# A four-layer graph network on one core: statistics and sums tile by tile inside the projections

### Which function is being tuned?

```python
h = relu(layernorm(x)); x = x + L0(h)   # attention, 4 heads: out[src] += softmax(...) * h[dst]
h = relu(layernorm(x)); x = x + L1(h)   # two GCN convolutions
h = relu(layernorm(x)); x = x + L2(h)   # messages x[src] * (edge_attr_64 @ W_edge), batch norm, residual
h = relu(layernorm(x)); x = x + L3(h)   # three steps of edge network and node network

# L1, twice (with W1, b1, then W2, b2); every node also has an edge to itself of weight 1
out  = segment_sum((t @ W)[src] * dinv[src] * w * dinv[dst], dst) + b
t    = 0.9 * out + 0.1 * t
# L2
h = relu(agg @ W_rel + b_rel + x @ W_root)
h = (h - mean) * rsqrt(var + eps) * gamma + beta      # over the nodes
return h + x @ W_res
# L3, per step: m = layer_norm(relu([e, n[src], n[dst]] @ W1e + b1e)) @ W2e ; agg = segment_sum(m, dst)
#               n = layer_norm(relu([n, agg] @ W1n + b1n)) @ W2n + b2n
```

### Which lines change?

In the layers' projections l1a, l2in and l3in the sum of the residual, its statistics and the projection become one pass (`streamed`): per step u, VectorE prepares tile u, aggregates tile u-1, takes statistics of tile u, and draws tile u-8. The square root and the reciprocal go chunk by chunk (`chunk_root`, `norm_chunk`). Per-tile instructions take the place of instructions on five tiles. ScalarE makes both `KEEP` and the staged tile in l1a. The mixes take their statistics five tiles behind the staging, in the same pass.

In the GCN, `draw_scaled` writes the scaled product into `ACC` itself, so `ACC` is not cleared and the own term is not added later. The factor 0.9 goes into `DINV9` and the biases; 0.1 times the residual and the bias are added in the first 28 units of the gather stages (`residual`), and the batch norm's beta in units 3 to 7 of l2. The output goes out in five DMAs. `KP` is 208, so POOL scatters 192 columns, and both scatters use 128 lanes, with three lanes that write to spare rows behind the lists.

```diff
-KP = 224
+KP = 208
...
+        lanes_value = BT[:, HW * EC:(HW + 1) * EC]
+        lanes_of = {"dst": BT[:, 10 * EC:11 * EC].bitcast(I32), "src": BT[:, 11 * EC:12 * EC].bitcast(I32)}
+        lanes_record = BT[:, 12 * EC:12 * EC + 2 * CH * REC].rearrange("p (s j c) -> p s j c", s=2, c=REC)
...
             for k in range(KP, EC):
                 pool.indirect_dma_start(
-                    by_src, bass.IndirectOffsetOnAxis(ap=place_of["src"][:, k:k + 1], axis=0),
-                    value[:, k:k + 1], None).then_inc(pairs_out[(k - KP) // CH % 2], 16)
+                    to_src, bass.IndirectOffsetOnAxis(ap=lanes_of["src"][:, k:k + 1], axis=0),
+                    lanes_value[:, k:k + 1], None).then_inc(pairs_out[(k - KP) // CH % 2], 16)
...
-                            by_dst, bass.IndirectOffsetOnAxis(ap=place_of["dst"][:, k:k + 1], axis=0),
-                            record[:, r, j, :], None).then_inc(scattered[r], 16)
+                            to_dst, bass.IndirectOffsetOnAxis(ap=lanes_of["dst"][:, k:k + 1], axis=0),
+                            lanes_record[:, r, j, :], None).then_inc(scattered[r], 16)
...
-            sp.wait_ge(finished, LAST)
-            sp.dma_start(out.rearrange("(t p) n -> p t n", p=P),
-                         X[:, :].rearrange("p (t n) -> p t n", t=T)).then_inc(out_done, 16)
+            for c in range(CHUNKS):
+                sp.wait_ge(drawn, T * (len(PHASES) - 1) + (c + 1) * CT)
+                sp.dma_start(out[c * CT * P:(c + 1) * CT * P, :].rearrange("(t p) n -> p t n", p=P),
+                             X[:, c * CT * D:(c + 1) * CT * D].rearrange("p (t n) -> p t n", t=CT)).then_inc(out_done, 16)
...
+                def chunk_root(c):
+                    act.wait_ge(chunk_moments, c0 + c + 1)
+                    act.activation(SD[:, c * CT:(c + 1) * CT],
+                                   MV[:, :].rearrange("p (t c) -> p t c", c=2)[:, c * CT:(c + 1) * CT, 1], ACT.Sqrt,
+                                   bias=EPSC[0:P, :]).then_inc(chunk_rooted, 1)
...
+                        if name in CHUNKED and t % CT == 0:
+                            act.wait_ge(chunk_ready, c0 + t // CT + 1)
...
+                        if name in CHUNKED and t % CT == CT - 1 and t + 1 < T:
+                            chunk_root(t // CT + 1)
...
-            project("l1a", func=ACT.Relu, row_source=rows_from(Y))
+            project("l1a", X, func=ACT.Relu, row_source=rows_from(ACC, AW), out=KEEP)
...
+            def streamed(name, prepare, draw, per_draw, before=None, late=None):
+                i, k = CHUNKED.index(name), PHASES.index(name) * T
+                b0, taken = cb.n, None
+                for u in range(T + CT + 4):
+                    if u < T:
+                        summed = prepare(u)
+                    if 0 <= u - 1 < T:
+                        ca.await_(taken)
+                        ins = dve.bn_aggr(MV[:, 2 * (u - 1):2 * u], ST[:, 6 * ((u - 1) % 2):6 * ((u - 1) % 2) + 6])
+                        if u % CT == 0:
+                            ca.link(ins)
+                            dve.sem_inc(chunk_moments, 1)
+                        else:
+                            ca.mark(ins)
+                    if u < T:
+                        ca.await_(summed)
+                        taken = ca.mark(dve.bn_stats(ST[:, 6 * (u % 2):6 * (u % 2) + 6], tile(X, u)))
+                    t = u - CT
+                    if 0 <= t < T and t % CT == 0:
+                        norm_chunk(i, t // CT)
+                    if 0 <= t - 3 < T:
+                        o = (t - 3) % 2
+                        dve.wait_ge(projected, k + t - 2)
...
+                        draw(t - 3, o).then_inc(drawn, 1)
...
             def draw_scaled(t, r):
-                return dve.tensor_scalar(tile(Y, t), product(r, 0), dinv(t), None, ALU.mult)
-            project("l1a", lambda t: normalize(X, t), 0, draw_scaled, 0)
+                return dve.tensor_scalar(acc(t), product(r, 0), dinv(t), None, ALU.mult)
...
+            def add_attention(t):
+                if t + 1 < T:
+                    shared.append(share_out(t + 1))
+                ca.await_(shared[t])
+                return ca.mark(dve.tensor_tensor(tile(X, t), acc(t), tile(X, t), ALU.add))
+            streamed("l1a", add_attention, draw_scaled, 0)
...
+            def residual(name, i):
+                if name == "l1a":
+                    link(dve.scalar_tensor_tensor(chunk(KEEP, i), chunk(KEEP, i), 0.1, over_tiles(bias(2)), ALU.mult, ALU.add))
+                else:
+                    link(dve.scalar_tensor_tensor(chunk(X, i), chunk(KEEP, i), 0.1, chunk(X, i), ALU.mult, ALU.add))
+                    link(dve.tensor_tensor(chunk(X, i), chunk(X, i), over_tiles(bias(3)), ALU.add))
...
+                    if isinstance(v, int) and 4 <= v < LATE and v % 4 == 0:
+                        residual(name, v // 4 - 1)
...
-                link_(dve.tensor_tensor(acc(t), acc(t), tile(Y, t), ALU.add))
-                link_(dve.scalar_tensor_tensor(acc(t), acc(t), dinv(t), bias(b), ALU.mult, ALU.add))
-                link_(dve.tensor_scalar(tile(KEEP, t), tile(KEEP, t), 0.0, 0.1, ALU.max, ALU.mult))
-                return dve.scalar_tensor_tensor(tile(KEEP, t), acc(t), 0.9, tile(KEEP, t), ALU.mult, ALU.add)
+                return dve.scalar_tensor_tensor(tile(KEEP, t), acc(t), DINV9[:, bass.ds(t, 1)], tile(KEEP, t), ALU.mult,
+                                                ALU.add)
...
+            def add_convolved(t):
+                return ca.mark(dve.scalar_tensor_tensor(tile(X, t), acc(t), DINV9[:, t:t + 1], tile(X, t), ALU.mult, ALU.add))
...
-            project("l2in", None, 0, draw_root, 1)
+            streamed("l2in", add_convolved, draw_root, 1)
...
-            chunks(6, add_bn)
...
+            streamed("l3in", add_bn, draw_tables(0), 0, before=(ROWS.index("l3in"), 1), late=draw_low(0))
...
-                def mix_stats(i):
-                    dve.wait_ge(mixed, (s * T + CT) + i * CT)
-                    stats(KEEP, i)
-                chunks(3, mix_stats)
+                def mix_stats(t, on):
+                    if on(6):
+                        ca.await_(taken[t - 6])
+                        ca.mark(dve.bn_aggr(MV[:, 2 * (t - 6):2 * (t - 5)], ST[:, 6 * (t % 2):6 * (t % 2) + 6]))
+                    if on(5):
+                        dve.wait_ge(mixed, s * T + t - 4)
+                        taken[t - 5] = ca.mark(dve.bn_stats(ST[:, 6 * ((t + 1) % 2):6 * ((t + 1) % 2) + 6], tile(KEEP, t - 5)))
```

154 lines of the change are left out of this document (91 added, 63 removed).

### What did one profiled run look like?

How to read it: one execution, slowest core, us unless ns; L and a number is a source line. 1 busy time by engine, 2 the same in 40 slices (tenths; PEclk the granted TensorE clock), 3 DMA queues, 4 the chain that set the end, 5 groups by cost and what they waited for, 6 DMA issues and landing times.

```text
span 5774.6 us, 102912 instructions
## 1 busy us (share of the span) xinstructions
PE 4091.6 (71%) x20576; PEld 2844.0 (49%) x20577; DVE 3882.8 (67%) x12620; ACT 2430.0 (42%) x7048; POOL 3644.4 (63%) x3671
## 2 busy tenths in 40 slices
PE   4766666888656666777477776777777777777775
PEld 2225555665435444444254444655555555555553
DVE  8998876777755556333556666677766777567774
ACT  1139887773322221000121112555555555555554
POOL 3767767887757773777357770477715777167770
PEclk6786656778778887666699997999989999999998
DMA  6127666666575653333144450366625666156660
GB/s 210 20 79 214 205 188 173 151 149 164 116 151 182 184 183 96 105 105 105 49 112 132 131 131 28 116 183 182 182 63 147 182 181 181 48 164 181 181 182 28
DMA packets 631299, 802.97 MB, mean 139 GB/s; under 512 B 314714, under 2 KB 469587, under 8 KB 631152
## 3 DMA queue, kind: packets, MB, share of 16 engines
q0 software_dynamic: 172672, 419.96, 26.6%
q1 hardware_dynamic: 393688, 294.33, 17.5%
q10 hardware_dynamic: 64792, 87.10, 5.4%
...
...
## 4 chain that ended last, share of the span: by engine, by line
DVE 25%; issue 21%; POOL 18%; PE 14%; DMA 10%; ACT 5%; DVEq 5%; ACTq 0%; SPq 0%; POOLq 0%
POOL gat L708 18%; DVE msg L1602 6%; PE ps L1674 6%; DVE small L1594 6%; DMA gat<-rows,DIDX 6%; PE ps L1728 4%; DVEq L378 3%; ACT small L933 3%; DVE KEEP L1166 2%; DMA gat<-rows_h,SIDX 1%; PE ps L1664 1%; ACT msg L843 1%; DVE wide L1284 1%; PE ps L1772 1%; DMA gat<-spill 1%
## 5 line engine op out<-in xcount | busy, mean ns | idle before, releaser
L708 POOL DMA_INDIRECT gat<-rows,DIDX x2640 | 2514.3, 952 | 1538.5 <-issue 723.4
L1195 DVE TENSOR_TENSOR ACC<-ps,ACC 125x256 f32 (+2 forms) x1540 | 635.8, 413 | 848.3 <-PE ps L1728 599.4
L1728 PE MATMUL ps<-msg,ohw 128*125 128x258 f32 (+1 forms) x3520 | 1012.3, 413 | 8.8 <-ACT ohw L923 8.3
L1728 PE MATMUL ps<-gat,oh 128*125 128x256 f32 x1760 | 705.3, 541 | 387.4 <-DMA gat<-rows,DIDX 277.6
L1728 PEld LDWEIGHTS ps<-gat,oh 128*125 128x125 f32 x1760 | 412.2, 259 | 607.6 <-issue 317.6
L1728 PEld LDWEIGHTS ps<-msg,ohw 128*125 128x125 f32 x3520 | 642.5, 203 | 93.1 <-ACT ohw L923 12.1
L1870 PE MATMUL ps<-BT,DH 125*128 x1320 | 368.1, 279 | 401.9 <-DVE msg L1602 277.2
L843 ACT ACTIVATE msg<-oh,gat 128x125 f32<-128x125 f32 x1760 | 521.3, 385 | 241.6 <-DMA gat<-rows_h,SIDX 197.4
L923 ACT ACTIVATE ohw<-DH,small 128x125 f32<-128x125 bf16 x1320 | 454.6, 392 | 338.6 <-DVE small L1589 338.6
L685 POOL DMA_INDIRECT by_dst<-BT x400 | 499.4, 1248 | 126.3 <-issue 120.1
L929 ACT ACTIVATE msg<-msg 128x512 f32<-128x512 f32 x660 | 415.8, 630 | 375.4 <-DVE msg L1602 375.4
...
## 6 DMA issues: line engine op xcount, KB each, us to landing
...
spill<-gat SPq DMA_DIRECT2D x220, 260.0 KB, 3.0
gat<-spill ACTq DMA_DIRECT2D x220, 260.0 KB
gat<-rows,DIDX POOLq DMA_INDIRECT x2640
turned_of<-msg SPq DMA_DIRECT2D x220, 192.0 KB, 2.1
...
ohT<-by_dst SPq DMA_DIRECT2D x220, 64.0 KB, 2.1
...
```

Of the source, the lines that this page charges most:

```text
L708: pool.indirect_dma_start(gat[:, r, g, 0:width], None, table, bass.IndirectOffsetOnAxis(ap=index[:, v * G + g:v * G + g + 1], axis=0)).the ...
L1195: dve.tensor_tensor(A[:, bass.ds(t * aw, width)], psum[6 + r % 2][0:P, 0:width], A[:, bass.ds(t * aw, width)], ALU.add).then_inc(acc_done, 1)
L1728: ins = pe.matmul(psum[6 + r % 2][0:P, 0:width], lhs(g), rhs(g), start=(g == 0), stop=(g == G - 1))
```

### How long did it take before?

| | us |
|---|---|
| median of three runs | 5776.06 |
| the profiled execution | 5776.31 |
| its span | 5774.60 |
| PE, DVE, POOL, ACT busy | 4091.6, 3882.8, 3644.4, 2430.0 |
| mean granted clock of TensorE | 0.845 |

### Faster or slower?

Change in run time: -3.8%.

The changed kernel takes 5553.88 us (median of 4 runs, 5552.05 to 5556.03), the kernel before, on the same chip, 5776.11 (4 runs, 5773.29 to 5779.61). The ratio is 0.9617, with a 95% interval from 0.9603 to 0.9631: 222 us less, where 207 were forecast (5569, range 5540 to 5625). The profiled execution has a span of 5552.2 us.

The account below looks back on a forecast made before the run. The prediction saw no single bound: POOL's gathers lead the chain with 18%, and node-stage savings count one for one. Its terms sum to 206.9 us, so 5776.3 - 206.9 = 5569 us, range 5540 to 5625.

Parts of the forecast that it names:

- Rival A: Scatters: 128 lanes do nothing, direction decides; 164.6 us gained in all, 5612 us; chance 0.13.
- rival B: Attention: the list reads stall its reloads, costing 47 us instead of 5; total 5611 us; chance 0.10.
- D: Merged stages: PE's clock stays at 0.5, about 224 us lost, 5793 us, slower than before; chance 0.02.
- C: Merged stages: VectorE becomes the bound by full instruction durations, together 17 us, total 5586 us; chance 0.12.
- Term 1: List permutation, KP 224 to 208: 16 steps fewer at 0.738 us each give 11.8 us.
- Term 2: Scatters with 128 lanes go 1.25 us apart; POOL's idle time in l1a's gathers goes, gain 14.5; attention loses 5.
- Term 3: l1a: merged pass at 1.6 us a draw gains 18.3 us; first gathers sooner behind the last draw gain 3.4.
- Terms 4, 5, 6, 8: Stages l1b, l2in, l3in and the output tail: gains of 23.2, 51.8, 32.1 and 20.8 us, in that order.
- Term 7: Three mixes: statistics move into the projection, gain counted as 13 us each, 39 in all.
- Term 9: Additions on VectorE in the gather stages of l1a, l1b and l2: cost 0 to 8 us, taken as 3.

Follow-up runs that it names:

- experiment 1: Changed kernel with both scatters at 125 lanes again, KP still 208; 5606.16 us, ratio 0.9715 against the kernel before.
- Experiments 1 and 3: The second of the two: changed kernel with 224 permutation steps and 176 scatters again; 5570.42 us, ratio 0.9655 against the kernel before.
- experiment 5: Changed kernel with ScalarE's two outputs of l1a and l2in swapped, staged tile before KEEP; 5544.32 us, ratio 0.9597 against the kernel before.

### Why the prediction held, and where it did not

The main mechanism held: node stages save one for one, and VectorE's work fits into the projections. Rival A (5612) is what experiment 1 built, and it measured 5606: the lanes do matter, by some 52 us. That A comes so near is partly luck too, as it is added up from the same terms. Rivals B and D did not come: the clock stayed at 0.86 to 0.90 in the merged stages. For C, VectorE is at 71% (42.30 of 59.82), 71% and 76% there, far from the 95% that would have shown it (C's terms add up to 16.1, not 17). One sign of being right did not come in full: no stretch with PE idle ahead of l1a, l2in and l3in was to be longer than 10 us, and two of them are 12.6 and 13.2.

- **Term 1, missed (11.8, measured 22.6).** The step that failed: 0.738 us a step taken as the permutation's own pace. It was the pace beside 125-lane scatters. I had the row for it, since the earlier trace rows shows POOL busy 111.59 of these 165.36 us, and took VectorE's time as independent of it. Experiments 1 and 3: 0.752 us a step, half of a scatter's pitch, beside 125 lanes, and 0.693 beside 128.
- **Term 2, the scatters: right mechanism, wrong size.** The pitch of 1.25 failed: 1.35 (mean durations 1036 and 1009 ns, with 0.30 of gap). It was taken from the gathers' 948 ns, and for a scatter by itself that is right: the median by_dst scatter takes 958 ns, and so do the 24 of them that have no VectorE operation beside them. The rest of the mean comes with VectorE at work: by_src scatters take 1072 ns in the mean beside the permutation (97 of them) and 1000 before it. The direction costs some 10 ns; the step that failed is the neighbour, taken as nothing, as in term 1. Nothing depended on it: by_src was done at 342.7, 8.5 before the permutation's end, the records at 1481.1 instead of the forecast 1447, still 19 us ahead of attention's end. The list reads landed in 9.6 and 37.6 us instead of the 17.7 and 51.6 of the earlier trace rows, before the first gather at 1566.47, and POOL's idle time of 14.83 went, as said. Attention's -5 came out as +0.9 over the max stage and attention together; with a spread of 10 us that says only that the reads did not cost rival B's 47.
- **Term 3, missed (18.3, measured 14.1; first gather 3.4, measured 5.6).** The step that failed: ScalarE's two outputs counted as throughput, 1.6 us a draw. They stood in a loop of 1.96 us, and three of the four borders took 3.2 us (the first 2.45) instead of 1.6 + 0.4. The changed kernel draws 1.51 to 1.54 us apart only where the loop has tiles in hand. With the order of experiment 5 the draws take 37.9 us; my course for them was 25.6 + 1.6 + 12.6 = 39.8.
- **Terms 4, 5, 6, 8: within 1.2 us each** (24.3, 53.0, 31.2, 21.3). The first draw of l2in comes 13.3 us behind the stage's start (2733.48 to 2746.78), 13.1 in the sum. Pricing VectorE's unrelated instructions by pitch held. The earlier trace rows has the first of the three draws on which the 0.34 us rests; the other two are:

```profile
3595.38 0.41 DVE L1560 TENSOR_TENSOR Y<-ps,BIAS 125x256 f32<-125x256 f32 x1
3595.71 0.41 DVE L1563 TENSOR_TENSOR wide<-ps,BT 125x256 f32<-125x256 f32 x1
```

- **Term 7, 44.7 against 39.** The mechanism held, and I had cut 13.8 to 13: a mix and its next gain 14.1, 14.6 and 15.9.
- **Term 9, missed (3, measured 12.6), and by its mechanism.** I asked what waits behind the addition in VectorE's queue, found 3.5 us of slack and was content. What was late was beside it: GpSimd, the bound of these stages, whose gathers grow from 0.95 to as much as 2.28 us (the first of l1a's additions, at 1576.52). Hence the l1a gather stage gained 9.8 instead of 14.5 (14.8 of idle time gone, some 4.6 of additions put in), and l1b and l2 lost 5.0 and 2.5.

The misses have opposite signs: +10.8 (permutation), +5.9 (attention), +5.7 (mixes), +2.4 (the e stages) and +2.2 (the first gather) against -9.2 (gather stages) and -4.2 (l1a). A total that is 15 us off was in part luck, which the table shows and the total does not.
